# Two quads of attention values in one bank, the last packed stream by DMA, first loads on two queues, all orders written anew

## The chip, the cores and the metric

One Trainium2 chip, eight cores. Every core runs the same program on two of the sixteen batch rows. The metric is the device time in microseconds of the slowest core; a run of the kernel before is the median of several executions.

## The reference, cut to what matters

Two pre-norm layers over tokens `x` of shape 16 x 256 x 128, all in float32:

```
x = x + attention0(layernorm(x))      # 16 heads of 8, softmax over 256 keys, output product
x = x + experts(layernorm(x))         # 8 dense experts 128->512->128, gated by entmax of 8 logits
x = x + attention1(layernorm(x))      # the same attention with biases and a rotary embedding
x = x + glu(layernorm(x))             # silu(x @ gate) * (x @ up), then down, hidden size 384
```

For one batch row, head `h`: `probs = exp(scale * q_h k_h^T - max)`, `out_h = probs @ v_h / sum(probs)`. The sum comes out of the same product as the values, because a column of ones stands beside the 8 value columns (VH = 9 columns a head).

## The kernel before, in words

**Streams and quads.** An attention of layer `l` on batch row `b` is a stream `(l, b)`: (0,0), (0,1), (1,0), (1,1). Its 16 heads are 4 quads `g` of 4 heads; a quad is 2 pairs `p`. For a pair TensorE makes scores (`score_pair`, L569), VectorE takes their maximum over keys (`max_of`, L964), the maxima are transposed (`m..` singles, L703) and added into the packed queries by VectorE (L1124), TensorE makes the scores again with the maximum in them (`exp_pair`, L586), ScalarE takes the exponential (`exp_of`, L763), and `value_group` (L607) multiplies the four heads' `val` with `probs` into one PSUM bank: head `j` of the quad writes rows `32j` to `32j+31` (VW = 32 columns of `val`, of which 9 are the head's own). `heads_out` (L772, ScalarE) copies the bank to `heads_T`. The `O` singles (L679 to L684) transpose `heads_T` back, one transpose per quad and half of the tokens (4 per `O` single, 8 `O` singles); VectorE divides (L1093, L1096); `C` (transpose), `J` (output product and residual) follow.

**Packing.** Scores need a packed tile `pack` in which each head has 32 rows. A stream is packed in one of two ways. By TensorE (streams in `PACKED_BY_PE`, before: (0,0) and (1,1)): 8 singles `q..`, `k..` of two products each (L702), each copied to `pack` by ScalarE (L761) or VectorE (L1075). By DMA (before: (0,1) and (1,0)): GpSimd fills `pack` with constants (`clear_pack`, L899), and SyncE issues three DMAs (`pack_parts`, L506 to L518): the first when both high parts of q and k are made (`qk_hi_made`), the second when the low part of q is (`wait_low`), the third when the low part of k is. In layer 1 the low parts come from `rope_low` (L1146), the high ones from `rope_hi` (L827), both after the rotary sums `rope_sum` (GpSimd for q, L866; VectorE for k, L1142).

**Experts.** 32 hidden chunks for each batch row (`first_product`, L629, L630, L633: three products in split precision), relu by ScalarE, `second_product` (L645) and the gated sum by VectorE (`gating`, L983). The singles `P1xa`, `P1xb` (L661) begin attention 1 with the transposes of the normalized tokens.

**Loads at the start.** SyncE issues the tokens of row 0 (128 KB), `first` (projection weights, identity, `wv0`, `key_col`: 256.5 KB), the tokens of row 1, waits for row 0's tokens, and then issues `w1` in four pieces, `second`, `w2`, `third` and the rest (L525 to L539).

**The order.** Each engine's order is written out by hand: tables give every unit a slot (`SCORES_AT`, `EXPS_AT`, `VALUES_AT`, `SINGLE_AT`, `MAXIMA_AT`, ... L69 to L257), and each engine emits its units in the order of their slots. Slots time nothing on the chip; waits on semaphores do. The tables `..._BANKS` give every unit its PSUM bank, and a unit waits for whatever stood in the bank before (`wait_bank`, L553). `WARM_AT` (38 entries) places products on a tile of zeros (`keep_warm`, L599, L605) into TensorE's order. Some slots to follow below: `P0xa` of row 0 at 232, first maximum of (0,0) at 418, first maximum of (1,0) at 3554, `P1xa` of row 1 at 4142, first maximum of (1,1) at 4457, last value group of (1,1) at 5077, the last sum `Fd` of row 1 on VectorE (L1137) at 5539.

Of the kernel before, what the change touches and what calls it, by code (L numbers as in the profile page):

```python
# [169 lines left out]
}  # L170
# [1090 lines left out]
```

## Time and profile before

| what | us |
|---|---|
| median of 3 runs (144.75 to 146.49) | 144.88 |
| the profiled execution's own time | 144.67 |
| its span, first to last instruction, slowest core | 142.9 |
| the cores' spans | 142.3 to 142.9 |
| TensorE busy in the span | 135.8 (95%) |
| VectorE busy | 95.5 (67%) |
| ScalarE busy | 88.0 (62%) |
| GpSimd busy | 33.5 (23%) |

The profiled execution's time is 1.77 us more than its span: that lies ahead of the first and behind the last instruction. PE is TensorE's products, PEld its weight loads, DVE VectorE, ACT ScalarE, POOL GpSimd, SPq the queue of SyncE.

### The profile page before, as it was taken

What the parts mean: (1) busy time and instruction counts of PE and PEld (TensorE: products, weight loads), DVE (VectorE), ACT (ScalarE), POOL (GpSimd) and SP (SyncE); (2) the same over time, 40 slices, a digit from 0 to 9 for tenths busy, and PEclk for the clock granted to TensorE, in tenths of its full rate; (3) what the DMA queues carried; (4) which work ended last, traced back from release to release, by engine and by line L of the source; (5) the groups of instructions that cost most, each with busy time, mean ns of one, the idle gap of its engine ahead of it and who ended that gap; (6) DMA issues with size and microseconds to landing.
All of it is one profiled execution on the core that took longest, in us unless ns stands there. A gap on an engine that the chain in (4) does not pass through costs nothing.

```text
span 142.9 us, 3319 instructions; the slowest of 8 cores (142.3 to 142.9 us)
## 1 busy us (share of the span) xinstructions
PE 135.8 (95%) x1242; PEld 108.1 (76%) x1250; DVE 95.5 (67%) x257; ACT 88.0 (62%) x180; POOL 33.5 (23%) x40
## 2 busy tenths in 40 slices
PE   7999899999899999999999999999899999998994
PEld 2388555565479999999999999999666856655872
DVE  5769999888555186553362371768789799864861
ACT  3158758697796767535337546334755977898340
POOL 8411800009239946009010100000052000010100
PEclk9999999999999999999999999999999999999999
DMA  4799999930000000000000006000000000000011
GB/s 90 150 257 294 353 163 285 303 132 0 2 5 0 0 0 5 0 0 5 0 0 2 5 0 220 5 2 0 0 0 5 0 0 5 0 0 5 0 37 37
DMA packets 4350, 8.45 MB, mean 59 GB/s; under 512 B 368, under 2 KB 2672, under 8 KB 4336
## 3 DMA queue, kind: packets, MB, share of 16 engines
q1 hardware_dynamic: 4336, 8.25, 20.4%
q8 instruction: 10, 0.16, 0.5%
q14 instruction: 4, 0.03, 0.1%
HBM read 6.41 MB, written 0.26 MB: 47 GB/s over the span
## 4 chain that ended last, share of the span: by engine, by line
PE 85%; DVE 6%; ACT 3%; issue 2%; DMA 2%; POOL 0%; DVEq 0%; ACTq 0%
PE pair L645 20%; PE pair L617 11%; PE pair L629 6%; PE pair L595 5%; PE pair L630 5%; PE pair L633 5%; PE pair L582 4%; DVE top L969 3%; PE pair L702 3%; PE pair L709 3%; PE pair L671 3%; PE pair L605 3%; PE pair L684 2%; PE pair L737 2%; ACT probs L761 2%
## 5 line engine op out<-in xcount | busy, mean ns | idle before, releaser
L761 ACT ACTIVATE hidden<-pair,second 128x256 f32<-128x256 f32 x64 | 28.4, 474 | 22.2 <-PE pair L633 16.5
L969 DVE TENSOR_REDUCE top<-pair 128x4 f32<-128x1024 f32 x32 | 38.2, 1221 | 5.0 <-PE pair L582 4.6
L761 ACT ACTIVATE probs<-pair 128x1024 f32<-128x1024 f32 x32 | 31.7, 1024 | 7.5 <-PE pair L595 7.2
L645 PE MATMUL pair<-w,hidden 128*128 128x128 f32 x256 | 34.9, 276 | 0.0
L645 PEld LDWEIGHTS pair<-w,hidden 128*128 128x128 f32 x256 | 31.7, 191 | 0.4
L629 PE MATMUL pair<-xM_hi,w_hi 128*128 128x256 f32 x64 | 21.9, 341 | 0.0
L633 PE MATMUL pair<-xM_lo,w_hi 128*128 128x256 f32 x64 | 18.1, 282 | 0.0
L630 PE MATMUL pair<-xM_hi,w_lo 128*128 128x256 f32 x64 | 18.0, 282 | 0.0
L617 PE MATMUL pair<-probs,val 128*32 128x256 f32 x256 | 16.8, 384 | 0.9 <-ACT probs L761 0.5
L983 DVE SCALAR_TENSOR_TENSOR x<-pair,gates,x 128x128 f32<-128x128 f32 x32 | 9.7, 346 | 10.9 <-PE pair L645 10.2
L582 PE MATMUL pair<-pack 32*128 32x256 f32 x128 | 14.0, 322 | 0.5 <-issue 0.2
L595 PE MATMUL pair<-pack 32*128 32x256 f32 x128 | 13.4, 324 | 0.6 <-DVE pack L1124 0.2
L882 POOL TENSOR_TENSOR w_lo<-w,w_hi 128x512 fp32r<-128x512 f32 x8 | 10.2, 1278 | 12.7 <-ACT w_hi L761 12.7
L629 PEld LDWEIGHTS pair<-xM_hi,w_hi 128*128 128x128 f32 x64 | 12.2, 190 | 1.0 <-issue 0.8
L605 PE MATMUL pair<-warm 128*128 128x512 bf16 x30 | 11.7, 478 | 1.4 <-DVE warm L1149 1.0
L595 PEld LDWEIGHTS pair<-pack 32*128 32x128 f32 x128 | 8.5, 183 | 5.1 <-issue 2.2
L630 PEld LDWEIGHTS pair<-xM_hi,w_lo 128*128 128x128 f32 x64 | 12.2, 191 | 0.1
L633 PEld LDWEIGHTS pair<-xM_lo,w_hi 128*128 128x128 f32 x64 | 12.1, 188 | 0.0
L617 PEld LDWEIGHTS pair<-probs,val 128*32 128x32 f32 x256 | 7.2, 109 | 5.8 <-ACT probs L761 1.5
L582 PEld LDWEIGHTS pair<-pack 32*128 32x128 f32 x128 | 8.7, 183 | 3.7 <-issue 1.7
L861 POOL TENSOR_TENSOR rstd<-var_eps,rsqrt_power 128x2 f32<-128x2 f32 x4 | 2.8, 701 | 29.1 <-DVE var_eps L956 29.1
L605 PEld LDWEIGHTS pair<-warm 128*128 128x128 bf16 x38 | 4.2, 115 | 5.8 <-issue 2.4
(118 smaller groups left out, 188.6 us busy)
## 6 DMA issues: line engine op xcount, KB each, us to landing
w<-in_w SPq DMA_DIRECT2D x8, 512.0 KB, 9.3
pack<-qk_parts SPq DMA_DIRECT2D x6, 256.0 KB, 3.2
third<-in_third SPq DMA_DIRECT2D x1, 898.0 KB, 12.9
wgu<-in_wgu SPq DMA_DIRECT2D x1, 384.0 KB, 11.3
first<-in_first SPq DMA_DIRECT2D x1, 256.5 KB, 4.1
x<-in_x SPq DMA_DIRECT2D x2, 128.0 KB, 3.3
out<-x SPq DMA_DIRECT2D x2, 128.0 KB, 1.8
wd<-in_wd SPq DMA_DIRECT2D x1, 192.0 KB, 12.2
```

The source lines that it names most:

```text
L582: last = mm(o[:, j, c, :], rows[:, 2 * g * T + c * P:2 * g * T + (c + 1) * P], rows[:, (2 * g + 1) * T:(2 * g + 2) * T], start=True, stop= ...
L595: last = mm(o[:, j, c, :], rows[:, (2 * g + 1) * T + c * P:(2 * g + 1) * T + (c + 1) * P], rows[:, 2 * g * T:(2 * g + 1) * T], start=True, ...
L605: mm(banks[WORK_BANKS["warm", n][0]][:, :], warm[:, :], warm[:, 0:1].to_broadcast([P, 512]), start=True, stop=True)
L617: last = mm(banks[bank_of(name, b)][32 * j:32 * j + VW, 0:T], val[b][:, (c * H + h) * VH:(c * H + h) * VH + VW], probs[:, quad_number(l, b ...
L629: mm(o, w1_hi[:, w], xM_hi[b][:, :], start=True, stop=False)
L630: mm(o, w1_lo[:, w], xM_hi[b][:, :], start=False, stop=False)
L633: mm(o, w1_hi[:, w], xM_lo[b][:, :], start=False, stop=True).then_inc(S["hidden_ready"], 1)
L645: last = mm(banks[WORK_BANKS["result", b, e][0]][:, tile * P:(tile + 1) * P], hidden[:, (NCH * b + c) % RING, tile * P:(tile + 1) * P], w2 ...
L761: return nc.scalar.activation(dst, src, func, **kw)
L882: g.tensor_tensor(w1_lo[:, cols], w1[:, cols], w1_hi[:, cols].bitcast(F32), ALU.subtract).then_inc(S["w1_lo_made"], 1)
L969: v.tensor_reduce(top[b][:, g, :, columns_of].rearrange("p c j -> p j c"), pair_banks("score", l, b, g, p), AX, ALU.max).then_inc(S["max_d ...
L983: last = v.scalar_tensor_tensor(x2[b][:, half], banks[WORK_BANKS["result", b, e][0]][:, half], gates[b][:, c, e:e + 1], (x1 if e == 0 else ...
```

## The change

- **Values of two quads in one bank** (`VQ = 2`). `val` is laid out with 32 columns a head (9 of its own, zeros between, and 9 zeros ahead: 1033 columns in place of 311). The first quad of a couple is multiplied from a window that has its 9 columns first, the second from a window that has 9 zeros and then its 9 columns; both accumulate into the same rows of one bank. `heads_out` runs once for a couple (8 in place of 16), an `O` single has 2 transposes in place of 4, and it waits for both couples. The rows of the output weights are permuted on the host to fit.
- **Stream (1,1) packed by DMA.** `PACKED_BY_PE` keeps (0,0) alone. The 8 singles `q1.`, `k1.` of row 1 go, with their 16 products and 8 copies; `pack1` of row 1 is the first half of `w1_hi`, which GpSimd fills once the first 16 hidden chunks of row 1 are done; SyncE issues the three DMAs.
- **First loads.** SyncE issues tokens 0 to 127 of row 0 (64 KB), then `first`, now identity and `key_col` only (64.5 KB), then row 1's tokens. ScalarE issues tokens 128 to 255 of row 0 (64 KB) and `proj` (192 KB: the projection weights and `wv0`) ahead of everything else in its order. The loads of `w1` and all behind them now wait for `proj`.
- `x4` is the memory of `x1`.
- **Orders anew.** All slot and bank tables differ. `WARM_AT` has 42 entries. GpSimd's order at the start is now `values` of row 0, `root0` of both rows, `values` of row 1, `top` of row 0, `pack0` of row 1; before it was `values` of row 1, `top` of row 0, `pack0` of row 1, `root0`, `values` of row 0, `root0`. `x2_bias` of row 0 moves from slot 4180 to 3120.

```diff
+VQ = 2
+VPAIRS = HG // VQ
...
-    (0, 0): [418, 464, 554, 599, 645, 704, 750, 809],
+    (0, 0): [402, 448, 538, 584, 630, 689, 734, 793],
...
-    (1, 1): [4457, 4510, 4555, 4601, 4660, 4731, 4809, 4883],
+    (1, 1): [4467, 4513, 4558, 4617, 4663, 4722, 4798, 4874],
...
-    (1, 1): [4805, 5008, 5040, 5077],
+    (1, 1): [4795, 5000, 5018, 5069],
...
-    ('P1xa', 1): 4142, ('P1xb', 1): 4152, ('m12', 0): 4157, ('P1q', 1): 4183, ('P1k', 1): 4213, ('P1v', 1): 4248,
+    ('m12', 0): 4076, ('P1xa', 1): 4087, ('P1xb', 1): 4097, ('P1q', 1): 4128, ('P1k', 1): 4158, ('P1v', 1): 4247,
...
-    ('P1v', 1, 0): 4330, ('rope_low', 1, 1): 4343, ('m13', 0, 0): 4434, ('m10', 1, 0): 4647, ('m11', 1, 0): 4718,
+    ('P1k', 1, 0): 4209, ('P1k', 1, 1): 4225, ('rope_k', 1, 0): 4245, ('rope_low', 1, 0): 4263, ('P1v', 1, 0): 4277,
+    ('rope_low', 1, 1): 4290, ('m13', 0, 0): 4390, ('m10', 1, 0): 4604, ('m11', 1, 0): 4709, ('O1b', 0, 0): 4768,
...
-SYNC_AT = {('pack1', 0): 3372, ('store', 0): 5394, ('store', 1): 5559}
+SYNC_AT = {('pack1', 0): 3213, ('pack1', 1): 4283, ('store', 0): 5415, ('store', 1): 5546}
...
-PACKED_BY_PE = [(0, 0), (1, 1)]
+PACKED_BY_PE = [(0, 0)]
...
+        pack1 = [sb("pack1_0", [P, HG * 2 * T], F32R), w1_hi[:, 0:HG * 2 * T]]
+        val = each("val", [P, VH + TC * H * VW])
+        heads_T = each("heads_T", [P, VPAIRS, T])
...
-            load_tokens(0)
+            sp.dma_start(x0[0][:, 0:P], t["x"][0, 0:P, :]).then_inc(S["x0_half_loaded"][0], 16)
             load(first[:, :], t["first"], S["first_loaded"])
             load_tokens(1)
-            sp.wait_ge(S["x0_loaded"][0], 16)
+            sp.wait_ge(S["proj_loaded"], 16)
             load_weight(w1, "w1")
...
+                        at = (c * H + HJ * g + j) * VW + VH * (1 - s)
+                        last = mm(banks[bank_of(name, b)][32 * j:32 * j + VW, 0:T], val[b][:, at:at + VW],
+                                  probs[:, quad_number(l, b, g) % PROBQ * HJ + j, c, :], start=(s == c == 0), stop=(s == VQ - 1 and c == TC - 1))
...
-                    for g in (HG - 2, HG - 1):
-                        pe.wait_ge(freed(f"V{l}{g}", b), freed_count(f"V{l}{g}", b))
-                    for g in range(HG):
-                        last = tr(o[:, g * P:(g + 1) * P], heads_T[b][:, g, c * P:(c + 1) * P], ident)
+                    for x in range(VPAIRS):
+                        pe.wait_ge(freed(f"V{l}{x}", b), freed_count(f"V{l}{x}", b))
+                        last = tr(o[:, x * P:(x + 1) * P], heads_T[b][:, x, c * P:(c + 1) * P], ident)
...
+            def heads_out(l, b, x):
+                act.wait_ge(S["values_ready"], quad_number(l, b, VQ * x + VQ - 1) + 1)
...
+            act.dma_start(x0[0][:, P:2 * P], t["x"][0, P:2 * P, :]).then_inc(S["x0_half_loaded"][1], 16)
+            act.dma_start(proj[:, :], t["proj"]).then_inc(S["proj_loaded"], 16)
...
             def clear_pack(l, b):
+                if (l, b) == (1, 1):
+                    pool.wait_ge(S["hidden_ready"], NCH * b + HG * 2 * T // P)
```

## Rows read from the trace of the kernel before

**Rows 1.** The page: head, busy time of each engine, granted clock in 40 slices.
```profile
span 142.9 us, 3319 instructions; the slowest of 8 cores (142.3 to 142.9 us)
...
PE 135.8 (95%) x1242; PEld 108.1 (76%) x1250; DVE 95.5 (67%) x257; ACT 88.0 (62%) x180; POOL 33.5 (23%) x40
...
PEclk9999999999999999999999999999999999999999
```

**Rows 2.** Busy time by stage (stretch: its length, busy us of each engine, clock, DMA share).
```profile
39.60:105.00 65.40, 64.72 (x584) 61.48 (x582) 35.88 (x129) 38.19 (x87) 17.41 (x15) 1.00 0.04 14
105.00:112.20 7.20, 7.05 (x61) 5.32 (x61) 5.84 (x12) 4.07 (x12) 2.14 (x3) 1.00 0.01 2
112.20:129.40 17.20, 16.65 (x199) 10.67 (x202) 14.09 (x26) 14.14 (x22) 0.71 (x1) 1.00 0.01 2
129.40:142.90 13.50, 10.83 (x73) 8.50 (x73) 7.30 (x25) 5.45 (x15) 0.70 (x1) 1.00 0.07 19
```

**Rows 3.** Timeline between P1xa of row 1 and the first score of (1,1).
```profile
105.01 0.46 PE L661 MATMUL pair<-first,xn 128*128 128x128 f32 x2
...
105.18 1.42 POOL L877 TENSOR_TENSOR x<-x,third 128x256 f32<-128x256 f32 x2 [1.00 <-DVE xn L961]
...
108.03 0.73 POOL L866 TENSOR_TENSOR rope<-rope 128x256 f32<-128x256 f32 x1 [1.43 <-DVE rope L1080]
...
108.79 0.94 ACT L761 ACTIVATE qk_parts<-rope 128x256 fp32r<-128x256 f32 x2 [3.00 <-POOL rope L866]
...
109.91 0.42 DVE L1146 TENSOR_TENSOR qk_parts<-rope,qk_parts 128x256 fp32r<-128x256 f32 x1
...
110.38 1.56 PE L702 MATMUL pair<-qk_parts,places 128*128 128x256 f32 x10
...
112.18 0.39 PE L582 MATMUL pair<-pack 32*128 32x256 f32 x2
...
112.61 0.74 PE L702 MATMUL pair<-qk_parts,places 128*128 128x256 f32 x4
```

**Rows 4.** Timeline of the start (start us, us, engine, line, what, idle before).
```profile
0.73 1.28 ACT L761 ACT_TABLE_LOAD   x1 [0.73 <-PEq L1251]
0.74 0.42 SPq L496 DMA_DIRECT2D x<-in_x  x1
...
3.39 0.49 DVE L949 BATCH_NORM_STATS2 stats<-x 128x6 f32<-128x128 f32 x2 [0.29 <-DMA x<-in_x]
3.53 0.15 PEld L605 LDWEIGHTS pair<-warm 128*128 128x128 bf16 x1 [0.28 <-issue]
3.95 0.15 PEld L605 LDWEIGHTS pair<-warm 128*128 128x128 bf16 x1 [0.28 <-issue]
4.38 0.15 PEld L605 LDWEIGHTS pair<-warm 128*128 128x128 bf16 x1 [0.28 <-issue]
...
5.67 0.45 PE L661 MATMUL pair<-first,xn 128*128 128x128 f32 x1 [0.23 <-DVE xn L961]
...
10.80 1.23 DVE L969 TENSOR_REDUCE top<-pair 128x4 f32<-128x1024 f32 x1 [0.70 <-PE pair L582]
```

**Rows 5.** Timeline around the DMA packing of (1,0), and of the first maximum there.
```profile
84.78 0.42 ACT L761 ACTIVATE qk_parts<-rope 128x256 fp32r<-128x256 f32 x1 [1.74 <-DVE rope L1142]
...
85.28 1.93 SPq L517 DMA_DIRECT2D pack<-qk_parts  x3
...
89.45 0.58 PE L582 MATMUL pair<-pack 32*128 32x256 f32 x8
...
89.99 1.23 DVE L969 TENSOR_REDUCE top<-pair 128x4 f32<-128x1024 f32 x1 [2.14 <-PE pair L582]
```

**Rows 6.** Timeline, GpSimd's fill of a 1024-column tile; first maxima of (1,1); last sum.
```profile
1.21 0.95 POOL L897 MEMSET top<- 128x1024 f32 x1
...
112.72 4.84 DVE L969 TENSOR_REDUCE top<-pair 128x4 f32<-128x1024 f32 x4
...
140.20 0.42 DVE L1137 TENSOR_TENSOR x<-x,pair 128x256 f32<-128x256 f32 x1 [0.81 <-PE pair L737]
```

**Rows 7.** Chain that ended last, two lots of O transposes (start us, us, what).
```profile
30.36 0.60 PE pair L684 x4
...
119.63 1.02 PE pair L684 x8
```

**Rows 8.** Landing of the packing DMAs: window 84 to 90 us, then 10 to 20 us.
```profile
DMA to landing us min/median/max: 2.5/2.6/2.6
...
DMA to landing us min/median/max: 3.7/3.8/4.5
```

More of the change, by code:

```diff
@@ L241 @@
 }
 ENTMAX_AT = {
-    (0,): [1615, 1618, 1625, 1742, 1750, 1764, 1772, 1783, 1791, 1799, 1939, 1947, 2032, 2040, 2051, 2059, 2067, 2075, 2104],
-    (1,): [2454, 2457, 2464, 2472, 2480, 2499, 2507, 2515, 2524, 2532, 2739, 2747, 2755, 2823, 2831, 2839, 2851, 2926, 2940],
-}
-POOL_AT = {('values', 1): 26, ('top', 0): 45, ('pack0', 1): 81, ('root0', 0): 187, ('values', 0): 213, ('root0', 1): 316,
[3 rows of a table removed]
-    ('x2_bias', 1): 4153, ('x2_bias', 0): 4180, ('rope_q', 1): 4268, ('rootF', 0): 5025, ('rootF', 1): 5314}
@@ new lines @@
+    (1,): [2468, 2471, 2478, 2564, 2572, 2582, 2590, 2659, 2667, 2675, 2818, 2826, 2875, 2883, 2891, 2899, 2907, 2915, 2922],
+}
+POOL_AT = {('values', 0): 26, ('root0', 0): 158, ('root0', 1): 270, ('values', 1): 296, ('top', 0): 340, ('pack0', 1): 377,
[4 rows of a table added]
+SYNC_AT = {('pack1', 0): 3213, ('pack1', 1): 4283, ('store', 0): 5415, ('store', 1): 5546}
+WARM_AT = [35, 39, 56, 74, 91, 108, 126, 143, 160, 177, 221, 260, 304, 314, 403, 455, 543, 583, 589, 644, 808, 812, 820, 829, 964,
+    1182, 1186, 4335, 4377, 4382, 4390, 4429, 4564, 4733, 4918, 5361, 5447, 5545, 5549, 5557, 5566, 5575]
@@ L377, in build @@
         first = sb("first", [P, FIRST_COLS])
+        proj = sb("proj", [P, PROJ_COLS])
         second = sb("second", [P, SECOND_COLS])
@@ L383, in part @@
             return of[:, at:at + cols]
-        wqk0 = part(first, FIRST_AT, "wqk0").rearrange("p (w m) -> p w m", w=2)
+        wqk0 = part(proj, PROJ_AT, "wqk0").rearrange("p (w m) -> p w m", w=2)
         ident, key_col = (part(first, FIRST_AT, n) for n in ("ident", "key_col"))
@@ L388, in build @@
         b2 = part(second, SECOND_AT, "b2")[0:E, :]
-        wv = [part(first, FIRST_AT, "wv0"), part(third, THIRD_AT, "wv1")]
+        wv = [part(proj, PROJ_AT, "wv0"), part(third, THIRD_AT, "wv1")]
         wo = [part(second, SECOND_AT, "wo0"), part(third, THIRD_AT, "wo1")]
@@ L408, in each @@
             return [sb(f"{name}_{b}", shape, dt) for b in range(B)]
-        x0, x1, x2, x3, x4 = (each(f"x{n}", [P, TC * P]) for n in range(5))
+        x0, x1, x2, x3 = (each(f"x{n}", [P, TC * P]) for n in range(4))
+        x4 = x1
         stats = {n: each(f"stats{n}", [P, TC, 6]) for n in NORMS}
@@ L424, in build @@
         pack0 = each("pack0", [P, HG * 2 * T], F32R)
-        pack = [pack0, [pack0[b] if (1, b) in PACKED_BY_PE else sb(f"pack1_{b}", [P, HG * 2 * T], F32R) for b in range(B)]]
-        val = each("val", [P, TC * H * VH + VW - VH])
+        pack1 = [sb("pack1_0", [P, HG * 2 * T], F32R), w1_hi[:, 0:HG * 2 * T]]
+        pack = [pack0, pack1]
+        val = each("val", [P, VH + TC * H * VW])
         top = each("top", [P, HG, TC, P])
-        heads_T = each("heads_T", [P, HG, T])
+        heads_T = each("heads_T", [P, VPAIRS, T])
         rsum = each("rsum", [P, TC, H])
@@ L454, in build @@
             **{n: [sem(f"{n}{k}") for k in range(LOADS)] for n in ("w1_loaded", "w2_loaded")},
+            "x0_half_loaded": [sem(f"x0_half_loaded{c}") for c in range(TC)],
             "single_free": [sem(f"single_free{k}") for k in range(BANKS)],
@@ L480, in by_head @@
         def by_head(values):
[L481 removed]
+            return values[:, VH:VH + TC * H * VW].rearrange("p (h w) -> p h w", w=VW)
         def head_values(values):
@@ L838, in _ @@
                     exp_of(l, b, g, p)
-                for l, b, g in HEADS_IN.get(s, ()):
-                    heads_out(l, b, g)
+                for l, b, x in HEADS_IN.get(s, ()):
+                    heads_out(l, b, x)
                 for b, c in RELUS_IN.get(s, ()):
@@ L939, in norm_stats @@
                 x = {"0": x0, "M": x1, "1": x2, "F": x3}[n][b]
-                if n == "0":
+                if n == "0" and b == 0:
+                    dve.wait_ge(S["x0_half_loaded"][c], 16)
+                elif n == "0":
                     dve.wait_ge(S["x0_loaded"][b], 16)
@@ L1219, in laid_out @@
     order = [h * HD + k for h, k in packed]
+    lanes = [(HJ * (VQ * x + s) + j) * HD + k for x in range(VPAIRS) for j in range(HJ) for s in range(VQ) for k in range(HD)]
     even = [h * HD + 2 * (k % (HD // 2)) for h, k in packed]
@@ L1237, in laid_out @@
         "first": np.concatenate([parts[n] for n in FIRST_AT], 1),
+        "proj": np.concatenate([parts[n] for n in PROJ_AT], 1),
         "second": np.concatenate([parts[n] for n in SECOND_AT], 1),
```

124 lines of the change are left out of this document (62 added, 62 removed), and 158 rows, old and new, of tables (EXPS_AT, EXP_BANKS, HIDDEN_AT, MAXIMA_AT).

## The prediction

> **What bounds the kernel now.** I read the page's head first: TensorE is busy 95% of a span of 142.9 us, VectorE 67%, ScalarE 62%, and the granted clock is full in every slice [rows 1]. A share over the whole span says little, so I read the busy time by stage next [rows 2]. From 39.6 to 105 us (the experts) TensorE has 64.7 of 65.4 us: there, work taken from it is time won. From 112.2 to 129.4 us (the rest of stream (1,1)) VectorE has 14.1 and ScalarE 14.1 of 17.2 us, close under TensorE's 16.7: work taken from TensorE alone is won only in part. From 105 to 112.2 us a serial chain runs (transposes, projections, rotary sums, low parts, packing, first scores) [rows 3]; TensorE fills it with other products. After 129.4 us it is a chain through all engines, TensorE busy 10.8 of 13.5 us. In the timeline of the start the chain is tokens landed, statistics, `P0xa` at 5.67 us, first maximum at 10.80 us [rows 4].
>
> **A ruler.** Slots time nothing, but they can be laid beside the trace. The first maximum of (0,0) has slot 418 and starts at 10.80 us [rows 4]; that of (1,0) 3554 and 89.99 us [rows 5]; that of (1,1) 4457 and 112.72 us; the last `Fd` sum 5539 and 140.20 us [rows 6]. The distances give 79.19/3136 = 25.25 ns, 22.73/903 = 25.17 ns and 27.48/1082 = 25.40 ns a slot. So a slot is worth 25.3 ns, evenly over the kernel: the tables are a forecast of their own order, good here to 0.2 us over thousands of slots. The new tables are the same kind of forecast, and I use their differences stage by stage, checking each against the rows, because the operations that are new (DMA from ScalarE, the third packing) are where such a forecast may fail.
>
> **Term 1, the start: -0.30 us.** The tokens' issue starts at 0.74 us and statistics begin at 3.39: 2.65 us for 128 KB [rows 4]. Now 64 KB go on each of two queues. ScalarE's table load (1.28 us) stood first in its order [rows 4]; if it stayed ahead of the two issues the second half would leave 1.3 us late, but the load belongs to the first activation, behind them, so I count no delay. The slots say 28 earlier for `P0xa` (232 to 204, 0.71 us) and 16 for the first maximum (418 to 402, 0.40 us). The rows cap the former: zero products start every 0.43 us (3.53, 3.95, 4.38) [rows 4], ten of them stand ahead of `P0xa` in both orders, the tenth starts at 4.81, so `P0xa` can't start before 5.24: at most 0.43 us won. The spacing of 0.43 us for 512 columns is that of 1.2 GHz although the granted clock reads full; part of what moves ahead will still run at that pace. I take -0.30, bounds +0.2 (a half lands later than the whole did) and -0.45. `first` and the tokens of row 1 keep their places in SyncE's queue. `w1` and all behind it go out about 1 us later (`proj` landed, in place of row 0's tokens); their first reader moves from slot 511 to 672, 4 us later, which hides it. GpSimd's order puts `top` behind a 1033-column `values`: two fills of 0.95 us [rows 6] and the roots end near slot 378, 24 slots (0.6 us) ahead of the first maximum; without that cover a late `root0` would show one for one.
>
> **Term 2, first maximum to `P1xa` of row 1: -0.99 us.** Eight `O` transposes of layer 0 go. A lot of eight took 1.02 us, a lot of four 0.60 [rows 7], so 0.128 us each, 1.02 us in all, four of them inside or at the edge of the experts, where TensorE is full. The slots: 3724 (418 to 4142) become 3685, 39 slots or 0.99 us. I take that; bounds -0.3 (only the full stage's share, some gone to bank waits, since a bank is now held over two quads) and -1.3. Four `heads_T` copies go too, off the path. The 128 value products of layer 0 stay in number and size. Five added zero products lie where TensorE waits in attention 0.
>
> **Term 3, `P1xa` to the first maximum of (1,1): +1.65 us.** This is the price. Before: 105.01 to 112.72, 7.71 us, of which the TensorE packing takes little, as the scores need only the first two singles. With DMA: both high parts are ready at 109.73 as before (108.79 + 0.94) [rows 3]; in (1,0) the issue followed 0.08 us after (84.78 + 0.42 = 85.20, issued 85.28), three issues took 1.93 us, so the third starts 1.31 us after the first [rows 5] and lands 2.6 us later [rows 8]: 109.81 + 1.31 + 2.6 = 113.72. The low part of k (110.33) does not gate it. With 0.13 us to start the scores and 0.54 from scores to maximum (89.45 to 89.99) [rows 5] it is 114.39, or +1.67. The slots: 315 become 380, +65 or 1.64 us. Two ways, one answer. Bounds: landing 2.5 gives +1.55; the three DMAs of (0,1) landed in up to 4.5 us beside weight loads [rows 8], +3.5. GpSimd now fills `pack1` in this window: `x2_bias` 105.18 to 105.9, two fills of 0.95 [rows 3, 6] to 107.8, and the rotary sum of q is due at 108.03. Cover 0.2 us; beyond it every tenth goes onto the path. The waits on SyncE hold back only the stores.
>
> **Term 4, first maximum to last value group of (1,1): -0.46 us.** Two of the eight packing singles (four products) and four `O` transposes leave this stage, 0.74 us (the last four products before) and 0.5 us of TensorE work [rows 3, 7], and with them ScalarE copies. VectorE is the next limit: maxima follow at 1.15 to 1.2 us (four in 4.84) [rows 6], and its work here is unchanged. Slots: 620 become 602, 0.46 us. Bounds 0 and -0.9 (under the 1.2 us of work, as VectorE's share caps it).
>
> **Term 5, the tail: -0.13 us.** Four `O` transposes go, 0.5 us of work, but the path there waits for the last copy of `heads_T`, which stays. Slots: 462 become 457. Bounds +0.1 and -0.5.
>
> **Sum.** -0.30 - 0.99 + 1.65 - 0.46 - 0.13 = -0.23 us. The profiled execution took 144.67, so 144.44; the median of the runs lies 0.21 above that execution: 144.65, given as 144.6. TensorE loses more work than that: 16 transposes at 0.128 and 16 packing products at 0.14 (ten in 1.56 us less the last one's own time, [rows 3]), 4.3 us, but most of it lay in stages that it does not set, or is paid back in the wait for a DMA.
>
> **Rivals.**
> *A, the packing lands late.* The start of the (1,1) maxima moves with the third DMA one for one, and VectorE has no slack behind it. For it: landings of 3.7 to 4.5 us in the same trace, and the GpSimd fills with 0.2 us of cover. Against it: at that time no other transfer is in flight (DMA share 0.01 [rows 2]) and (1,0), in like quiet, had 2.6. From 0.23 us more it is slower than before. With 0.6 us more 145.2; at 4.5 us landing, 146.5.
> *B, TensorE's relief counts in full.* Terms 4 and 5 give -0.9 and -0.5 in place of -0.46 and -0.13: -0.81 more, 143.8. For it: TensorE's 16.7 of 17.2 us. Against it: VectorE and ScalarE at 82%.
> *C, the split loads do nothing.* Both halves land when the whole did, as the time is latency. Then term 1 is 0: 144.95, no change. For it: half the bytes need not mean less time when 2.65 us hold only 128 KB.
> The Trainium skill says in "DMA: Bandwidth & Descriptors", section "Issuing engines are not separate DMA queues", that DMAs started from several engines end on the same 16 DMA engines and interleave, so that only the time to initiate them is saved. By it C is the result, 144.95. No row of before has two queues at work.
> *D, the clock falls.* In the packing gap TensorE loses 12 of the 16 packing products and gets zero products in their place. The clock is full in every row of before [rows 2]. If it fell to 1.2 GHz there, TensorE's 3 to 4 us of work in the gap would take twice as long: 148.
>
> **Chances.** Forecast (143.9 to 144.95) 0.50; A 0.23; B 0.13; C 0.10; D 0.04. The range takes in B's 143.8 and A up to half of its span: 143.6 to 146.0. Two per cent is 2.9 us, about what a measurement of this kernel tells from no change. No case but D reaches it: faster 0.01, same 0.95, slower 0.04.
>
> **What would show it.** Start: `P0xa` near 5.3 us and the first maximum near 10.5 (C: 5.6 and 10.8; below 5.2 my cap is wrong). Middle: `P1xa` of row 1 near 103.7. Packing: DMA landing 2.6 us, first maximum of (1,1) about 9.4 us behind `P1xa`; over 9.7 is A. Then first maximum to last `Fd` sum near 26.9 us in place of 27.5; under 26.3 is B. Clock 1.00 in every stretch, else D. If `P1xa` comes no earlier than 104.7, term 2 is wrong; if the gap between the first scores and the second stream shows ScalarE or GpSimd as releasers of the DMA issue, term 3 is.

## The result, and the profile after

| | before | after |
|---|---|---|
| median of the runs (us) | 145.57 (144.75 to 146.49, 4 runs) | 148.99 (146.92 to 151.00, 4 runs) |
| the profiled execution | 144.67 | 148.78 |
| spans of the eight cores | 142.3 to 142.9 | 142.3 to 147.0 |

The ratio is 1.0168, 95% interval 1.0086 to 1.0249: the changed kernel is slower, by less than 2% or by a little more. The forecast was 144.6 with a range to 146.0; the time lies outside it. The ratios here and below leave out executions that count as disturbed (here two of the four after, 149.19 and 151.00; further down five of ten of `w1_not_behind_proj` and one of ten of `gap_filled`), and as half-clock stretches are the change's own doing, as shown below, such ratios are low.

The first view of after is the list of cores.

```profile
core 0: 145.8 us, clock 0.988
core 1: 142.3 us, clock 1.000
...
core 5: 147.0 us, clock 0.977
```

Before, all eight cores were within 0.6 us at a clock of 1.000. Now they differ by 4.7 us, and three of the eight (1, 4 and 6) kept a full clock. So there are two questions: what the change does on an undisturbed core, and what holds up the others. Core 1 answers the first. Its timeline, at the five places that answer to [rows 3, 4, 6]:

```profile
3.02 0.42 DVE L962 BATCH_NORM_STATS2 stats<-x 128x6 f32<-128x128 f32 x2
...
5.23 0.65 PE L666 MATMUL pair<-first,xn 128*128 128x128 f32 x2
...
10.23 1.23 DVE L982 TENSOR_REDUCE top<-pair 128x4 f32<-128x1024 f32 x1 [0.87 <-PE pair L585]
...
103.17 0.56 PE L666 MATMUL pair<-first,xn 128*128 128x128 f32 x2
...
112.76 2.36 DVE L982 TENSOR_REDUCE top<-pair 128x4 f32<-128x1024 f32 x2 [1.90 <-PE pair L585]
...
139.58 0.42 DVE L1151 TENSOR_TENSOR x<-x,pair 128x256 f32<-128x256 f32 x1 [0.81 <-PE pair L743]
```

| step | before | forecast | core 1 after | difference |
|---|---|---|---|---|
| first maximum of (0,0) | 10.80 | -0.30 | 10.23 | -0.57 |
| from there to `P1xa` of row 1 | 94.21 | -0.99 | 92.94 | -1.27 |
| from there to the first maximum of (1,1) | 7.71 | +1.65 | 9.59 | +1.88 |
| from there to the last `Fd` sum | 27.48 | -0.59 | 26.82 | -0.66 |
| sum | 140.20 | -0.23 | 139.58 | -0.62 |

On a core at full clock terms 2 to 5 hold: each has its sign and is off by at most 0.3 us. The first row of the table and its sum must be read with care, because the column before is core 0, one of the two that start latest. Before, the three lower rows are the same on all eight cores (94.21 to 94.24, 7.70 to 7.72, 27.46 to 27.48 us), and only the first maximum differs, from 10.18 to 10.81. Core 1 of before has 10.18 there and its last sum at 139.58, the very time of core 1 after. So term 1 won nothing, and the three lower rows add up to -0.05 us where the forecast had +0.07. The price of the packing is more on other cores: 9.46 to 10.02 us over the eight, 9.76 in the middle, which is 2.05 over before. The serial stretch of (1,1) shows the price where the forecast put it (TensorE, then SyncE's issues, core 1):

```profile
104.19 1.97 PE L678 MATMUL pair<-xT,third 128*128 128x256 f32 x8
107.12 0.71 PE L685 MATMUL pair<-third,xT 128*128 128x128 f32 x4 [0.97 <-DVE rope L1093]
...
112.21 0.52 PE L585 MATMUL pair<-w_hi 32*128 32x256 f32 x8 [0.41 <-DMA w_hi<-qk_parts]
```
```profile
108.06 2.10 SPq L520 DMA_DIRECT2D w_hi<-qk_parts  x3
```

Issue at 4.89 us behind `P1xa` (forecast 4.80), first score at 9.04 (8.84). The median landing there was 2.7 us.

The second question is core 5, the slowest. By the same rows its first maximum starts at 10.20, as on core 1; its `P1xa` at 106.17, 3.0 us later than on core 1; its first maximum of (1,1) at 116.19, 3.4 later; its last sum at 144.28, 4.7 later. Busy time by stretch on core 5 (TensorE, its loads, VectorE, ScalarE, GpSimd, then clock, DMA share, GB/s):

```profile
13.00:21.90 8.90, 6.94 (x73) 4.01 (x72) 8.15 (x11) 5.07 (x8) 3.43 (x3) 1.00 1.02 330
21.90:25.30 3.40, 3.40 (x22) 1.68 (x24) 2.11 (x3) 2.10 (x3) 0.00 (x0) 0.50 1.02 279
...
117.50:120.90 3.40, 3.33 (x27) 1.63 (x27) 2.57 (x3) 0.00 (x0) 0.00 (x0) 0.50 0.00 0
```

Twice, for 3.4 us, the granted clock is 0.50, that is 1.2 GHz in place of 2.4. In the same stretch before, core 0 did 43 products at 1.00; here it is 22. What TensorE did ahead of the first fall, and what SyncE had issued:

```profile
19.25 0.50 PE L585 MATMUL pair<-pack 32*128 32x256 f32 x4
21.32 0.39 PE L585 MATMUL pair<-pack 32*128 32x256 f32 x2 [1.57 <-DMA pack<-qk_parts]
```
```profile
5.50 1.75 SPq L499 DMA_DIRECT2D w<-in_w  x4
...
12.21 2.11 SPq L520 DMA_DIRECT2D pack<-qk_parts  x3
```
```profile
pack<-qk_parts SPq DMA_DIRECT2D x3, 256.0 KB, 7.5
```

The packing DMAs of stream (0,1), which the change doesn't touch, took a median of 7.5 us to land. Before they took 3.8 on core 0, and nothing waited [rows 8]. TensorE stood 1.57 us for them, and then the clock fell. On the other cores of this execution the wait was 2.11 us on core 0, which has a half-clock stretch at the same place, and 0.97 and 0.98 on cores 6 and 3, which have none there. The `w` loads were issued from 5.50 us on, 2.1 later than before (3.38 on core 0); over the eight cores it is 4.23 to 6.23 after and 2.98 to 3.46 before.

The late fall follows the packing gap of (1,1). Core 2, two stretches:

```profile
110.00:115.00 5.00, 3.12 (x35) 1.75 (x39) 2.12 (x4) 3.13 (x4) 0.00 (x0) 1.00 0.39 135
115.00:118.40 3.40, 3.40 (x29) 1.77 (x23) 2.40 (x4) 0.00 (x0) 0.00 (x0) 0.50 0.00 0
```

TensorE was busy 3.12 of the 5 us ahead of it. Before, the same part of the kernel had 4.86 of 5:

```profile
108.00:113.00 5.00, 4.86 (x54) 3.67 (x54) 4.13 (x9) 4.11 (x11) 0.73 (x1) 1.00 0.01 3
```

### The profile page after: what moved, and what is told of

Same layout as the page of the kernel before. It is cut to its first block, busy times and chain, and to the rows that moved or that the text cites. A ratio compares the mean times of both kernels' runs of the same rounds, so it can differ in the third digit from the quotient of the medians.

```text
span 147.0 us, 3245 instructions; the slowest of 8 cores (142.3 to 147.0 us)
## 1 busy us (share of the span) xinstructions
PE 136.6 (93%) x1222; PEld 105.9 (72%) x1222; DVE 94.1 (64%) x257; ACT 83.5 (57%) x164; POOL 36.6 (25%) x42
## 4 chain that ended last, share of the span: by engine, by line
PE 69%; DVE 12%; DMA 10%; ACT 3%; issue 2%; SPq 2%; DVEq 0%; ACTq 0%
PE pair L650 20%; PE pair L622 10%; PE pair L634 5%; DMA pack<-qk_parts 5%; PE pair L635 5%; PE pair L638 5%; DVE top L982 5%; PE pair L585 4%; PE pair L598 4%; PE pair L608 3%; DMA x<-in_x 3%; PE pair L715 2%; DMA w_hi<-qk_parts 2%; PE pair L743 2%; SPq L520 2%
## 5 line engine op out<-in xcount | busy, mean ns | idle before, releaser
L622 PE MATMUL pair<-probs,val 128*32 128x256 f32 x256 | 17.7, 405 | 1.6 <-ACT probs L767 1.2
L608 PE MATMUL pair<-warm 128*128 128x512 bf16 x42 | 15.7, 463 | 1.7 <-DVE warm L1163 1.0
L891 POOL TENSOR_TENSOR w_lo<-w,w_hi 128x512 fp32r<-128x512 f32 x8 | 10.1, 1278 | 12.5 <-ACT w_hi L767 12.4
L634 PEld LDWEIGHTS pair<-xM_hi,w_hi 128*128 128x128 f32 x64 | 12.2, 191 | 0.6 <-issue 0.4
L585 PE MATMUL pair<-pack 32*128 32x256 f32 x96 | 10.4, 333 | 2.3 <-DMA pack<-qk_parts 1.6
L635 PEld LDWEIGHTS pair<-xM_hi,w_lo 128*128 128x128 f32 x64 | 12.2, 191 | 0.0
L598 PE MATMUL pair<-pack 32*128 32x256 f32 x96 | 10.6, 325 | 0.1
L585 PEld LDWEIGHTS pair<-pack 32*128 32x128 f32 x96 | 6.5, 188 | 5.5 <-issue 1.8
L880 POOL TENSOR_TENSOR ent_t<-ent_t,half_power 128x8 f32<-128x8 f32 x4 | 6.5, 1637 | 11.0 <-DVE ent_t L1038 11.0
## 6 DMA issues: line engine op xcount, KB each, us to landing
w<-in_w SPq DMA_DIRECT2D x8, 512.0 KB, 10.1
```

The source lines that it names most:

```text
L585: last = mm(o[:, j, c, :], rows[:, 2 * g * T + c * P:2 * g * T + (c + 1) * P], rows[:, (2 * g + 1) * T:(2 * g + 2) * T], start=True, stop= ...
L598: last = mm(o[:, j, c, :], rows[:, (2 * g + 1) * T + c * P:(2 * g + 1) * T + (c + 1) * P], rows[:, 2 * g * T:(2 * g + 1) * T], start=True, ...
L608: mm(banks[WORK_BANKS["warm", n][0]][:, :], warm[:, :], warm[:, 0:1].to_broadcast([P, 512]), start=True, stop=True)
L622: last = mm(banks[bank_of(name, b)][32 * j:32 * j + VW, 0:T], val[b][:, at:at + VW], probs[:, quad_number(l, b, g) % PROBQ * HJ + j, c, :] ...
L634: mm(o, w1_hi[:, w], xM_hi[b][:, :], start=True, stop=False)
L635: mm(o, w1_lo[:, w], xM_hi[b][:, :], start=False, stop=False)
```

## Experiments

**Theory 1**: the loads of `w1` and all behind them, now waiting for `proj`, run into the packing of (0,1); TensorE waits, and its clock falls. **Theory 2**: the gap of (1,1) leaves TensorE so little that its clock falls there too. **Rival**: neither clock nor loads matter much, and the third packing or the new orders cost the time by themselves. A third theory, on the start, came from the first four runs. Each run gives the mean granted clock of every core in every execution; how many of them lie below 1.000 turned out to be the sharpest measure, as the time shows only the slowest core.

**`w1_not_behind_proj`**: the changed kernel with one wait changed.
```diff
-            sp.wait_ge(S["proj_loaded"], 16)
+            sp.wait_ge(S["x0_half_loaded"][0], 16)
             load_weight(w1, "w1")
```


> The changed kernel, but the w1 loads wait for the first half of row 0's tokens, as before, not for proj. In the changed kernel the w1 loads were issued at 5.50 us on core 5 (before: 3.38) and the packing DMAs of (0,1) landed up to 7.7 us after their issue; on cores 0 and 5 the granted clock then fell to half from 21.5 to 24.9 us. Theory 1 (the weights now stand in the way of the packing of (0,1), and TensorE's wait for it brings the first fall of the clock): w1 issued near 3.0 us, packing of (0,1) lands in 3 to 4.5 us, no core has a half clock between 20 and 26 us, the slower cores' second maximum group is about 2 us earlier; the fall near 115 us stays on some cores, total 146 to 147. Rival (the two queues at once slow all first loads, whoever waits for what): the packing of (0,1) still lands in 5 us or more on some cores, and the early fall stays.

**`gap_filled`**: the changed kernel with eight more zero products in the gap, and banks for them (the end of the table `WARM_AT` is shown).
```diff
-     1182, 1186, 4335, 4377, 4382, 4390, 4429, 4564, 4733, 4918, 5361, 5447, 5545, 5549, 5557, 5566, 5575]
+     1182, 1186, 4200, 4209, 4218, 4227, 4236, 4335, 4377, 4382, 4390, 4429, 4433, 4437, 4441, 4564, 4733, 4918, 5361, 5447, 5545, 5549, 5557, 5566, 5575]
```


> The changed kernel with 8 more products on zeros in TensorE's order, 5 ahead of the values projection of row 1 (where it waited 1 us) and 3 ahead of the first score of (1,1) (where it waited 0.4 to 0.7 us for the packing DMAs). Theory 2 (the DMA packing of (1,1) leaves TensorE thin from 106 to 115 us, and the clock falls behind that, on four of eight cores from 114.5 to 117.9 us): fewer or no cores with the fall near 115 us, each such core about 1.5 us shorter; total 145.5 to 147.5 as the early fall stays. Rival (the fall comes of the maxima and exponentials behind the first scores, or of the chip's power and not of this core's idle time): as many cores with the fall near 115 us as in the changed kernel, no time won.

**`both_mended`**: both edits.

> Both edits in one: w1 not behind proj, and the 8 products on zeros. Theory (two falls of the clock and nothing else make the changed kernel slow; without them the new order does what its slots say): clock 1.000 on all cores, spans 142.1 to 143.0, total 144.2 to 144.9, the same as the kernel before. Rival (the DMA packing costs by itself, beyond the clock): clock 1.000 but spans 143.5 or more, total over 145.5.

**`before_with_new_loads`**: the kernel before, with nothing of the change but the first loads: halves of the tokens on two queues, `proj` of its own from ScalarE, and the wait of `w1` for it.
```diff
-            load_tokens(0)
+            sp.dma_start(x0[0][:, 0:P], t["x"][0, 0:P, :]).then_inc(S["x0_half_loaded"][0], 16)
...
-            sp.wait_ge(S["x0_loaded"][0], 16)
+            sp.wait_ge(S["proj_loaded"], 16)
```


> The kernel before with the new first loads alone (tokens of row 0 in two halves on two queues, proj apart, w1 behind proj); all orders and the packing as before. Theory 1 (the loads alone bring the late packing of (0,1)): the packing DMAs of (0,1) land in 5 us or more on some cores, the first maximum is at most 0.4 us earlier, and some cores show a half clock near 21 to 25 us; total 145 to 147. Rival (the new order of stream (0,0) and (0,1) brings it): clock full on all cores, packing lands in 3.7 to 4.5 us, total 144.4 to 144.8.

| kernel | median of all executions (us) | ratio, 95% interval | cores below full clock, all executions |
|---|---|---|---|
| before (beside these) | 144.79 | | 8 of 200, all in two executions of 159.8 and 159.9 us |
| after (its ratio is to a before of 145.57) | 148.99 | 1.0168 (1.0086 to 1.0249) | 15 of 32 |
| `w1_not_behind_proj` | 147.30 | 1.0082 (1.0043 to 1.0122) | 31 of 80 |
| `gap_filled` | 146.67 | 1.0112 (1.0069 to 1.0155) | 6 of 80 |
| `both_mended` | 145.72 | 1.0053 (1.0018 to 1.0087) | 0 of 80 |
| `before_with_new_loads` | 147.39 | 1.0153 (1.0095 to 1.0211) | 20 of 40 |

The two mends are different ones, and in the profiled executions each is without its own fall. With `w1` early the packing DMAs of (0,1) land in 3.1 to 4.3 us on the eight cores, no core waits for them, and no core has a half-clock stretch near 22 us in the profiled execution; the late one stays, on cores 3, 5 and 6. Core 3 there has the same picture as above:

```profile
110.00:115.00 5.00, 3.12 (x37) 1.80 (x39) 2.31 (x3) 3.08 (x3) 0.00 (x0) 0.99 0.33 115
115.00:119.00 4.00, 4.00 (x39) 2.11 (x35) 3.19 (x5) 0.47 (x1) 0.00 (x0) 0.59 0.00 0
```

With the gap filled, core 4, whose `P1xa` comes within 0.2 us of that of core 2 above, has 3.70 in place of 3.12 us in the same five, and the clock holds behind it:

```profile
110.00:115.00 5.00, 3.70 (x37) 2.12 (x41) 2.25 (x4) 3.31 (x4) 0.00 (x0) 1.00 0.43 147
115.00:118.40 3.40, 3.31 (x43) 1.92 (x39) 3.40 (x5) 0.40 (x1) 0.00 (x0) 1.00 0.00 0
```

Busy time alone doesn't decide it: core 7 of `w1_not_behind_proj` had 3.06 of the same five and stayed at 1.00, and core 3 of after had 4.05 and fell. What is shown is that more products there make the falls rare (15 of 32 and 31 of 80 against 6 of 80 and 0 of 80), not how little is too little.

`before_with_new_loads` makes the early fall with nothing else of the change, on cores 0, 2, 4 and 6. Core 4 issued `w` at 6.20, its packing landed in 6.6 us, TensorE waited 1.85 and then ran 6.8 us at half clock; the time is 1.5% over before. The first is SyncE's timeline, the second TensorE's, the third a stretch:

```profile
6.20 1.90 SPq L498 DMA_DIRECT2D w<-in_w  x4
```
```profile
22.42 0.77 PE L584 MATMUL pair<-pack 32*128 32x256 f32 x4 [1.85 <-DMA pack<-qk_parts]
```
```profile
22.50:29.30 6.80, 6.47 (x45) 2.98 (x50) 3.44 (x4) 2.66 (x4) 0.00 (x0) 0.50 0.94 310
```

In that execution the waits were 0.95, 1.30, 1.85 and 2.10 us on the cores that fell, and 0.55 and 0.74, or none, on the others. The length of the wait doesn't decide it alone either: 0.95 was enough here, and 0.97 and 0.98 in after, 0.96 and 0.98 in `gap_filled` brought no fall. Its first maxima start at 9.90 to 10.69 us, 10.35 in the mean against 10.46 before, so on the orders of before the new loads win 0.1 us at the start. `both_mended` refutes the rival for the most part: third packing, new values and new orders are all there, and 1.68% has become 0.53%. It doesn't meet its own expectation, though (144.2 to 144.9): 145.72 lies just over the 145.5 that its rival named, so the packing costs something beside the clock.

What is left are 0.9 us. The first maximum of `both_mended` starts anywhere from 10.0 to 11.3 us over the cores, and the (1,1) packing still costs its +1.9. Four more runs take them apart. **Theory 3**: VectorE's instructions ahead of the first scores stand still until a fill on GpSimd ends.

**`mended_fills_early`**: `both_mended` with `val` and `top` filled first.
```diff
- ('values', 1): 296,
- ('top', 0): 340,
+ ('values', 1): 110,
+ ('top', 0): 70,
```


> The kernel both_mended with GpSimd's fills of val (row 1) and top (row 0) moved ahead of its first root, to where it idles from 1.9 to 4.0 us; only pack0 of row 1 stays behind the roots. In both_mended the first maximum starts anywhere from 10.0 to 11.3 us by core; on core 5 VectorE's copy into pack took 0.85 us (0.47 on core 4) and ended when GpSimd's fill of top, begun before it, ended. Theory 3 (GpSimd's fills now lie beside VectorE's chain to the first maximum and hold it up): the first maximum at 10.0 to 10.5 us on all cores, the slowest core 0.5 to 0.8 us shorter, total 144.6 to 145.2. Rival (the spread comes of TensorE's clock rising at another time on each core): the spread stays 1 us or more, no time won.

**`packed_by_tensor`**: `w1_not_behind_proj` with stream (1,1) packed by TensorE as before, its slots those of before less 55 from the singles of (1,1) on; values of two quads in one bank stay.
```diff
-PACKED_BY_PE = [(0, 0)]
+PACKED_BY_PE = [(0, 0), (1, 1)]
...
-SYNC_AT = {('pack1', 0): 3213, ('pack1', 1): 4283, ('store', 0): 5415, ('store', 1): 5546}
+SYNC_AT = {('pack1', 0): 3213, ('store', 0): 5339, ('store', 1): 5504}
```


> The changed kernel with w1 not behind proj, and with stream (1,1) packed by TensorE again: from the normalization of row 1 on, the orders of the kernel before, 55 slots earlier, banks newly given; values of two quads in one bank stay. No products on zeros are added. Theory (the DMA packing costs 1.65 us on the path, beside what it does to the clock): full clock on all cores, P1xa of row 1 to first maximum of (1,1) 7.4 us (9.4 in both_mended), spans 1.2 to 1.4 us under those of both_mended, total 144.0 to 144.8. Rival (the (1,1) stage is set by VectorE and ScalarE and takes the time back): total 145.5 or more.

**`tensor_fills_early`**: `packed_by_tensor` with the fills as in `mended_fills_early`.

> packed_by_tensor with the fills of GpSimd moved ahead as in mended_fills_early. If theory 3 and the price of the DMA packing are both right this beats both kernels: first maximum 10.0 to 10.5 us, spans 140.8 to 141.8, total 143.0 to 143.8, against 144.8 for before. Rival: the gains don't add, total over 144.3.

**`tensor_old_loads`**: `tensor_fills_early` with the first loads of before.

> tensor_fills_early with the first loads of the kernel before (row 0's tokens in one, all projection weights in first, all on SyncE's queue). Term 1 of the prediction (the split loads win 0.30 us, at most 0.43): first maximum 0.3 us later on the same kernel, total 0.3 us more than tensor_fills_early. Rival C (they win nothing): same time within 0.1 us.

| kernel | median (us) | ratio, 95% interval | first maximum, over cores |
|---|---|---|---|
| before (beside these) | 144.70 | | 10.2 to 10.8 |
| `mended_fills_early` | 145.91 | 1.0081 (1.0054 to 1.0108) | 10.9 to 11.7 |
| `packed_by_tensor` | 144.69 | 0.9995 (0.9965 to 1.0025) | 10.0 to 11.1 |
| `tensor_fills_early` | 145.35 | 1.0035 (0.9992 to 1.0078) | 10.8 to 11.5 |
| `tensor_old_loads` | 145.23 | 1.0007 (0.9971 to 1.0042) | 10.9 to 11.5 |

`packed_by_tensor` against `both_mended`: 144.69 to 145.72, so the third packing by DMA, with its filled gap and the orders that go with it, costs 1.0 us, and without it the kernel is level with before. In `packed_by_tensor`, `P1xa` to the first maximum of (1,1) takes 8.1 us on all eight cores (7.71 before; 7.4 was expected), in `both_mended` 9.77. `tensor_old_loads` shows no difference between the new and the old loads (1.0007 against 1.0035, intervals overlapping; its rival C came, not the 0.3 us). But it was built on `tensor_fills_early`, where a fill holds up the start on every core, so a small gain of the loads could not show there; the 0.1 us of `before_with_new_loads` is the better measure.

One core in one execution of `packed_by_tensor` and one in one of `tensor_fills_early` fell below full clock (147.87 and 147.2 us), beside the executions of 160 us.

Moving the fills early missed (145.91 against 144.6 to 145.2, and 145.35 against 143.0 to 143.8): it made the first maximum late on all cores. That miss showed the mechanism. The 1.93 us fill of `pack` now stood directly behind the `rstd` of row 1, in the way everywhere, where in `packed_by_tensor` a fill is in the way on some cores only. VectorE on cores 3 and 4 of `packed_by_tensor`, then GpSimd on core 4:

```profile
8.17 0.59 DVE L1260 TENSOR_SCALAR xn<-x,mean_var,rstd 128x128 f32<-128x128 f32 x2
8.68 0.48 DVE L1374 TENSOR_SCALAR pack<-pair,first 128x256 fp32r<-128x256 f32 x1
10.05 2.36 DVE L1268 TENSOR_REDUCE top<-pair 128x4 f32<-128x1024 f32 x2 [0.89 <-PE pair L873]
```
```profile
8.44 1.46 DVE L1260 TENSOR_SCALAR xn<-x,mean_var,rstd 128x128 f32<-128x128 f32 x2
8.95 0.94 DVE L1374 TENSOR_SCALAR pack<-pair,first 128x256 fp32r<-128x256 f32 x1
11.11 1.23 DVE L1268 TENSOR_REDUCE top<-pair 128x4 f32<-128x1024 f32 x1 [1.22 <-PE pair L873]
```
```profile
8.87 0.95 POOL L1194 MEMSET top<- 128x1024 f32 x1
9.76 1.92 POOL L1199 MEMSET pack<- 128x1024 f32 x2
```

These VectorE instructions (two `xn`, then one `pack`) take 0.59 and 0.48 us on one core, 1.46 and 0.94 on the other, where all end at 9.89 to 9.90, just behind the end of the `top` fill (9.82). Of the two `xn`, one took 0.39 and the other 1.20 us there. It is so on cores 1 and 4 here and on 1, 5 and 6 of `both_mended`. Which of them is held can be read from core 1 of after, where `xn` was through by 8.96 and `pack` then ran beside the same fill of `top` in its usual time:

```profile
8.89 0.47 DVE L1088 TENSOR_SCALAR pack<-pair,first 128x256 fp32r<-128x256 f32 x1
```
```profile
8.83 1.09 POOL L906 MEMSET top<- 128x1024 f32 x1
```

So it is `xn` that a fill holds, and `pack` stands in line behind it. It works the other way round too: where `xn` came first, the fill took longer, 1.09 us in place of 0.95. It isn't the only cause of a late start: on core 7 of `packed_by_tensor` (first maximum 11.1) these instructions are barely longer, 0.67 and 0.47 us, and the statistics of row 1 came late, at 6.84 us with 1.13 us of waiting for its tokens. The last three runs place the fills.

**`tensor_fills_placed`**: `packed_by_tensor`; `val` and `top` first, `pack` only once the first scores are begun.
```diff
+                if (l, b) == (0, 1):
+                    pool.wait_ge(S["score_ready"], 1)
                 for w in range(2):
```


> packed_by_tensor with GpSimd's fills moved: val and top of batch 0 and val of batch 1 are filled before the first rstd (from 0.74 us on), and the pack fill of stream (0,1) waits for the first score product. No fill then runs between the rstd of row 1 (about 7 us) and the first scores (about 9.9 us). Theory 3 (VectorE's xn and pack instructions stand still until a fill of GpSimd ends): xn takes 0.34 us each and pack 0.48 on every core, the first maximum starts at 10.0 to 10.2 us on all eight cores (packed_by_tensor: 10.0 to 11.1, tensor_fills_early: 10.8 to 11.5), spans 141.3 to 142.2, time 144.0, ratio 0.993 to 0.997. Rival (the late cores are late for their loads, not for the fills): the first maximum still spreads from 10.0 to 11.1 and the time is that of packed_by_tensor, 144.7. Cost to look for: pack fill 10 to 12 us beside the first maxima (2.36 us for two); if the maxima stretch too, the gain is lost again.

**`tensor_fills_old_order`**: `packed_by_tensor` with before's order of fills on GpSimd.

> packed_by_tensor with GpSimd's fills in the order of the kernel before: val of batch 1, top and pack before the first rstd (0.74 to 4.7 us), val of batch 0 between the two rstd. The rstd of row 0 comes 0.6 us later, that of row 1, which the first scores wait for, does not. Theory 3: no fill between 7 and 10 us, first maximum 10.0 to 10.4 on all cores, time 144.1, ratio 0.993 to 0.998. Rival (loads): first maximum spreads to 11.1, time 144.7.

**`mended_fills_placed`**: `both_mended` with the fills placed.

> both_mended (stream (1,1) still packed by DMA, weights not behind proj, warm products in the gap) with the fills placed as in tensor_fills_placed. Theory 3: first maximum 10.0 to 10.3 on all cores, time 145.2 to 145.5 against 145.7 of both_mended. Against tensor_fills_placed, which differs in who packs stream (1,1) and in the warm products of the gap: the DMA packing costs 1.0 to 1.2 us (first maximum of (1,1) 9.3 us behind P1xa of row 1 against 7.8). Rival (the DMA packing costs nothing once the clock is held and the start is even): both kernels end within 0.3 us of each other.

| kernel | median (us) | ratio, 95% interval | first maximum, over cores |
|---|---|---|---|
| before (beside these) | 144.78 | | |
| `tensor_fills_placed` | 144.65 | 0.9977 (0.9943 to 1.0010) | 10.3 to 10.8 |
| `tensor_fills_old_order` | 145.76 | 1.0052 (1.0019 to 1.0085) | 11.2 to 12.7 |
| `mended_fills_placed` | 145.54 | 1.0066 (1.0039 to 1.0092) | 10.1 to 10.9 |

With no fill in the way the spread shrinks from 1.1 us to 0.5, `xn` takes 0.59 to 0.60 and `pack` 0.47 to 0.48 on all eight cores, and the same fill of `pack`, moved beside the first maxima, doesn't hold them up (core 0):

```profile
8.45 0.60 DVE L1262 TENSOR_SCALAR xn<-x,mean_var,rstd 128x128 f32<-128x128 f32 x2
8.96 0.48 DVE L1376 TENSOR_SCALAR pack<-pair,first 128x256 fp32r<-128x256 f32 x1
10.32 2.36 DVE L1270 TENSOR_REDUCE top<-pair 128x4 f32<-128x1024 f32 x2 [0.89 <-PE pair L873]
```
```profile
10.35 1.84 POOL L1201 MEMSET pack<- 128x1024 f32 x2 [2.46 <-PE pair L873]
```

The mechanism holds, the expected 144.0 doesn't: 144.65 is the time of `packed_by_tensor` again. In the profiled execution the slowest core, 6, was held up elsewhere. Seven cores have their last `Fd` sum at 138.8 to 139.3 us, against 139.6 to 140.2 before; core 6 loses 1.4 us between its first maximum and `P1xa` (94.66 us, the others 93.25 to 93.54) and has it at 140.22. That stall is described at the end.

The old order of fills cost 1.1 us, which I had called harmless. On all eight cores the `rstd` of row 0 starts at 4.64 (4.00 where nothing holds it), then the two `xn` take 1.02 us in place of 0.60 beside a fill of `val`, and `P0xa` starts at 6.48. It isn't the tokens' doing: before, the same order ended in time because the fills of `val` took 0.36 us (311 columns) in place of 0.96 (1033), and the `rstd` of core 1 started at 4.04. From there the cores part. On four the first maximum starts at 11.2 us; on cores 1, 2, 6 and 7 it starts at 12.4 to 12.7, and the kernel's time goes by these. What differs is the pace of TensorE, here on core 0 and then on core 1:

```profile
7.15 0.71 PE L961 MATMUL pair<-xT,proj 128*128 128x128 f32 x4
7.92 0.61 PE L961 MATMUL pair<-xT,proj 128*128 128x128 f32 x4
```
```profile
7.36 1.15 PE L961 MATMUL pair<-xT,proj 128*128 128x128 f32 x4
8.73 1.06 PE L961 MATMUL pair<-xT,proj 128*128 128x128 f32 x4
```

Both waited 1.04 to 1.08 us for `xn` ahead of `P0xa`; behind it the one runs at full pace and the other at about half until 10 us, although the granted clock of core 1 reads 1.00 there (that of core 6, with the same pace, 0.72). This is what the rival of `mended_fills_early` named, TensorE's pace rising at another time on each core, and it costs 1.3 us. In the eleven executions without that of 160.43 us, 10 of 88 cores of this kernel lie below full clock, against none of 96 each in the two other kernels with placed fills.

`mended_fills_placed` against `tensor_fills_placed` gives the DMA packing's price a second time: 0.9 us. No version measured here is faster than before; `tensor_fills_placed` can't be told from it.

## Why the prediction failed

*Terms 2 to 5* come out on a core at full clock: -1.27, +1.88 and -0.66 against -0.99, +1.65 and -0.59. The price was somewhat too low, 2.05 us in `both_mended` on every core (9.77 against 7.71 to 7.72).

*Term 1* was mis-sized: -0.30 was forecast and nothing came. Over the eight cores the first maximum of before starts at 10.2 to 10.8 and that of after at 10.0 to 10.8, with means of 10.46 and 10.43, and the kernel's time goes by its slowest core. The forecast took 3.39 us, on core 0, for the start of the statistics before. Over the eight cores they start at 3.02 to 3.47, 3.19 in the mean, and the halves can't bring them ahead of 3.02: VectorE is filling `places` from 1.34 to 3.10 us, and on six of eight cores of after they start at 3.02. The two late cores of after, 4 and 6 (10.8), were late for different loads:

```profile
3.79 0.49 DVE L962 BATCH_NORM_STATS2 stats<-x 128x6 f32<-128x128 f32 x2 [0.69 <-DMA x<-in_x]
```
```profile
6.08 0.44 PE L666 MATMUL pair<-first,xn 128*128 128x128 f32 x2 [1.04 <-DMA first<-in_first]
```

On core 4 the tokens of row 0 themselves landed in 3.0 to 3.2 us (2.1 to 2.4 on cores 0, 1, 2 and 6), on core 6 `first` landed late, and core 4 of before had waited 1.15 us for `first` too. The forecast followed row 0's tokens alone. Its step on GpSimd (the fills end 0.6 us ahead of the first maximum, which covers them) held in this execution by luck: `xn` got ahead of the fill of `top` on all eight cores, and in `both_mended`, with the same fills at the same place, it did not on three. A fill needn't end late to cost, only begin ahead of `xn`.

*Term 1's second step* was the first real failure: "`w1` and all behind it go out about 1 us later ... their first reader moves from slot 511 to 672, 4 us later, which hides it". The delay was 2.1 us on core 5 (3.38 on core 0 before, to 5.50), and I looked at the readers of the weights, not at what shares their way. The packing DMAs of (0,1) go out at 12.2 us behind them and landed in 3.3 to 4.6 us over the cores before, in 4.4 to 7.6 after. I had those landings in hand [rows 8] and used them for (1,1), where no load runs, and not for (0,1), where the loads had just been moved. The Trainium skill, "DMA: Bandwidth & Descriptors", section "Issuing engines are not separate DMA queues", says that DMAs interleave on the same engines whichever engine starts them. I used it only to doubt the gain. The trace agrees with it on the loss too, at a DMA share of 1.02 from 13 to 21.9 us.

*Rival D* was the second failure: right mechanism and right place, 0.04 of chance, and "148" for its price. The late fall costs 1.3 us on core 5 (28.09 from the first maximum of (1,1) to the last sum, against 26.82 on core 1), and 1.1 to 1.2 on cores 2, 3 and 7. The argument against it, that the clock is full in every row of before, was none: before had 4.86 of 5 us of products in that place, and the change takes twelve of them away and adds a wait. The early fall, a wait of 1.57 us and 1.4 us of half clock behind it, I didn't name at all.

*Rival A* (a late landing in (1,1)) is a small part: 2.7 us on core 1 in place of 2.6; on core 5, 3.2 us and with it 0.4 more between `P1xa` and the first maximum. Its sign (over 9.7 us from `P1xa` to the first maximum) can't tell it from a price set too low: `both_mended` has 9.77 on all cores, and on cores 0 and 4, with landings of 2.6 us, TensorE doesn't wait for the DMA at all there. *Rival B* didn't come (-0.66 against -0.59). *Rival C* (the split loads do nothing) came for term 1, at a chance of 0.10. Row 0's 128 KB landed 2.2 us behind its issue on core 1 before, the halves after in 2.1 and 2.3.

*The parts together.* With both falls gone the ratio goes from 1.68% to 0.53%, about 1.7 us, and the median of all executions from 148.99 to 145.72; with the packing by TensorE to -0.05%, another 0.8 to 1.0 us. Together that is the change's loss. How the first part divides between the two falls isn't measured well. By the ratios the mends give 1.2 us (the wait) and 0.8 us (the gap) taken one at a time, with overlapping intervals; by the medians it is 1.7 and 2.3, the other way round. Each alone gives less than the two together, as the slowest core decides.

## What to carry to other kernels

Before a transfer is delayed, list what is issued behind it and beside it, not only who reads it: here 1 to 3 us on a weight load that nobody needed yet stretched the landing of a small transfer on the path from 3.3 to 4.6 us to as much as 7.6. When work is taken from TensorE next to a wait, look at what is left there on each side of the wait: the price of the gap is the gap, and then, on some cores, a stretch at 1.2 GHz behind it. Compare a core with the same core or all with all: the slowest core before against an undisturbed one after shows a gain of 0.6 us that isn't there. And with eight cores read the slowest core's stalls: a mean gain that all of them have is lost to one stall on one of them.

## What the runs showed of the hardware

- **Half clock behind a wait.** TensorE's granted clock went to 0.50 for 3.4 us (once 6.8) behind waits of 0.95 to 2.11 us at a DMA share of 0.97 to 1.07, and behind a gap with 3.12 of 5 us busy; other waits of 0.96 to 0.98 us, and a gap with 3.06 of 5, brought no fall. The number of cores concerned varied from one execution to the next (2 to 5 of 8 for after), so such a kernel's times spread: 146.92 to 151.00.
- **Half pace at a clock that reads full.** At the start of `tensor_fills_old_order` four products took 1.15 us on core 1 and 0.71 on core 0, both with a granted clock of 1.00 in the stretch.
- **A fill on GpSimd and VectorE's `xn` hold each other.** A `TENSOR_SCALAR` from SBUF to SBUF took 1.20 us in place of 0.34 and ended just behind the fill; where it came first the fill took 1.09 us in place of 0.95. The `TENSOR_SCALAR` from PSUM took 0.47 beside a fill, and `TENSOR_REDUCE` from PSUM stayed at 1.18 us each. The Trainium skill, "SBUF — State Buffer", section "SBUF: two separate sides", tells of a port pair that VectorE's faster modes and GpSimd share, one of them blocking for the other's whole instruction. These rows agree with it if `xn` runs in such a mode, which no row shows.
- **A stall without a releaser, left open.** In four of the thirteen profiled executions one core stood 0.55 to 0.81 us in the midst of value products at 27 to 28 us, waiting for nothing that the profile shows, and was then the slowest core or next to it. By the time from the first maximum to `P1xa` it cost 1.1 to 1.4 us. The same place shows a wait of 0.28 us and a loss of 0.9 on core 2 of `packed_by_tensor` and core 7 of `tensor_fills_early`. Here it is in `tensor_fills_placed`, core 6 (span 142.9, the other cores 141.5 to 142.2):

```profile
25.61 1.06 PE L910 MATMUL pair<-probs,val 128*32 128x256 f32 x14
27.49 0.59 PE L910 MATMUL pair<-probs,val 128*32 128x256 f32 x2 [0.81 <-issue]
```

All these kernels have the new loads with `w1` early; whether that is its cause wasn't tried, nor whether it is what separates the best execution of `tensor_fills_placed` (143.80) from its median. Before may have something like it: in 9 of the 85 executions of before run beside the experiments one core, at full clock, is 1.1 to 2.1 us longer than the next, and none of them was profiled.
